# Where the single-block batch of a top MLP stands in a software-pipelined kernel: block 0 instead of block 6

**Profiler page.** One profiled execution on the slowest core, in us unless ns is written; L12 is line 12 of the kernel. 1 busy time (PEld: TensorE's weight loads), 2 busy tenths in 40 slices (PEclk: granted clock), 3 DMA queues, 4 the chain that ended last, 5 costly groups with the idle time before them and its releaser, 6 DMA issues.

```text
span 346.0 us, 7258 instructions
## 1 busy us (share of the span) xinstructions
PE 328.1 (95%) x2865; PEld 151.3 (44%) x2865; DVE 277.1 (80%) x408; ACT 161.9 (47%) x261; POOL 173.8 (50%) x174
## 2 busy tenths in 40 slices
PE   2879999989999999999999999999999999999976
PEld 2752333334334543453344544543343454545536
DVE  4785899789989971998899877985999486799811
ACT  1047336546563656447535754256545653144222
POOL 5777777777777787777777787720000000000000
PEclk9999999999999999999999999999999999999999
DMA  5951686999799967997999799957998778800000
GB/s 127 172 102 19 153 225 184 232 257 243 175 238 256 281 163 173 263 237 177 252 253 240 187 226 253 224 130 164 269 250 205 184 220 224 238 1 2 2 0 4
DMA packets 38709, 62.35 MB, mean 180 GB/s; under 512 B 11744, under 2 KB 16732, under 8 KB 38676
## 3 DMA queue, kind: packets, MB, share of 16 engines
q1 hardware_dynamic: 32046, 58.62, 68.8%
q0 software_dynamic: 5440, 1.40, 3.4%
q10 hardware_dynamic: 1190, 1.88, 2.1%
HBM read 28.94 MB, written 1.48 MB: 88 GB/s over the span
## 4 chain that ended last, share of the span: by engine, by line
PE 90%; DVE 3%; DMA 3%; ACT 2%; issue 2%; ACTq 0%; DVEq 0%
PE ps L923 47%; PE ps L907 9%; PE ps L881 4%; PE ps L960 4%; PE ps L993 4%; PE ps L1005 3%; PE ps L979 3%; PE ps L911 3%; PE ps L951 3%; PE ps L861 2%; DMA ta<-in_tbl_dram 2%; PE ps L841 2%; PE ps L850 1%; DVE prod L700 1%; PE ps L1014 1%
## 5 line engine op out<-in xcount | busy, mean ns | idle before, releaser
L406 POOL DMA_INDIRECT emb<-in_tbl_dram,ids_sb x170 | 173.6, 1021 | 53.9 <-issue 51.5
L923 PE MATMUL ps<-prod,w 128*64 128x512 f32 x768 | 183.9, 596 | 0.0
L700 DVE TENSOR_TENSOR prod<-ta,tb 128x512 f32<-128x512 f32 x240 | 149.8, 693 | 4.9 <-PE ps L923 4.7
L923 PEld LDWEIGHTS ps<-prod,w 128*64 128x64 f32 x768 | 53.4, 136 | 82.9 <-issue 58.5
L704 DVE TENSOR_TENSOR prod<-ta,tb 128x1024 f32<-128x1024 f32 x60 | 69.3, 1226 | 4.8 <-PE ps L923 4.8
L446 ACT ACTIVATE sq<-ps 128x1024 f32<-128x1024 f32 x40 | 40.7, 1024 | 18.9 <-PE ps L881 14.4
L907 PE MATMUL ps<-sq,w 128*64 128x512 f32 x128 | 33.7, 603 | 0.0
L710 DVE TENSOR_REDUCE z1h<-ps 128x32 f32<-128x512 f32 x16 | 11.0, 688 | 21.7 <-ACT x1s L471 21.5
L440 ACT ACTIVATE xp<-ps 72x1024 bf16<-72x1024 bf16 x15 | 14.5, 1015 | 21.9 <-PE ps L861 21.9
L503 ACT ACTIVATE gram<-ps 128x400 f32<-128x400 f32 x30 | 13.5, 500 | 19.4 <-PE ps L960 19.0
L881 PE MATMUL ps<-xp,sel 72*64 72x512 bf16 x128 | 20.1, 384 | 1.4 <-ACT x0c L452 0.8
(11 more groups left out here) (89 smaller groups left out, 256.1 us busy)
## 6 DMA issues: line engine op xcount, KB each, us to landing
ta<-x1s SPq DMA_DIRECT2D x120, 256.0 KB
tb<-x0d SPq DMA_DIRECT2D x45, 512.0 KB, 8.0
emb<-in_tbl_dram,ids_sb POOLq DMA_INDIRECT x170
x0d<-x0c ACTq DMA_DIRECT2D x15, 96.0 KB
w<-in_W_slots_dram SPq DMA_DIRECT2D x2, 384.0 KB, 8.7
wt<-in_W_top_dram SPq DMA_DIRECT2D x1, 512.0 KB
ta<-in_tbl_dram ACTq DMA_DIRECT2D x5, 78.1 KB
w<-in_W_tiles_dram SPq DMA_DIRECT2D x1, 384.0 KB, 9.7
```

What stands on the lines that cost most here:

```text
L406: pool.indirect_dma_start(emb[:, k % NEMB, f, :], None, t[f"tbl_{SLOTS[f]}"], bass.IndirectOffsetOnAxis(ap=ids_sb[:, F * k + f:F * k + f + ...
L700: nc.vector.tensor_tensor(prod[:, g % 2, j, cols], a0(i)[:, p, :] if u == 0 else ta[:, u % 2, i, cols], tb[:, u % 3, j, cols], ALU.mult).t ...
L923: ins = nc.tensor.matmul(ps[H * p:H * p + H, X2B + u % 2, :], w1[:, q, :], prod[:, g % 2, j, NH * p:NH * p + NH], start=q == 0, stop=q == ...
```

**Timings so far.**

| what | value |
|---|---|
| median of 3 runs | 348.63 us (348.6 to 348.99) |
| the profiled execution | 347.89 us, its span 346.0 us |
| TensorE (PE) busy | 328.1 us, 95% |
| VectorE (DVE) busy | 277.1 us, 80% |
| ScalarE (ACT) busy | 161.9 us, 47% |
| GpSimd (POOL) busy | 173.8 us, 50%, all in the first 235 us |
| chain that ended last | PE 90%, DVE 3%, DMA 3%, ACT 2% |
| granted TensorE clock | 1.00 |

**Task.**

```python
e = jnp.stack([tbl_f[ids[:, f]] for f in range(24)], axis=1)      # (1024, 24, 16)
Xk, outs = e, []
for W in (W0, W1, W2):                                            # 64 outputs each
    Wr = W.reshape(24, Xk.shape[1], 64)
    Xk = jnp.einsum('bfd,bhd,fho->bod', e, Xk, Wr)
    outs.append(Xk.sum(axis=2))
h = jnp.concatenate([*outs, dense_ctx], axis=1)                   # (1024, 208)
h = jnp.maximum(h @ W_top1 + b_top1, 0.0)                         # 512
h = jnp.maximum(h @ W_top2 + b_top2, 0.0)                         # 256
y = h @ W_top3                                                    # 1
```

**Patch.** The MLP batches are cut in another way. Each entry is the first block, the number of blocks and the base step.

```diff
-BATCHES = [(0, 2, 48), (2, 2, 96), (4, 2, 144), (6, 1, 168)]
+BATCHES = [(0, 1, 24), (1, 2, 72), (3, 2, 120), (5, 2, 168)]
 TAIL = (7, 1, None)
```

**Predicted.** TensorE was taken to bound the loop nearly everywhere; moved batches summed to zero, at best -0.8 us, with waits of 1 to 2 us in units 4-5 and about half in unit 2: 349.5 us, range 346.8 to 352.5.

**Effect.** The edit cost 0.95% of the run time.

The four executions of the changed kernel took 351.91, 352.81, 357.21 and 357.97 us; their median is 355.01 us, against 348.62 us before. They stand at two levels some 5 us apart, and the comparison on record, a ratio of 1.0095 (95% interval 1.0061 to 1.0129), is of the two lower ones. In two later sessions, on two chips, all eight executions took 357.4 us or more (ratios 1.0261, 1.024 to 1.0281, and 1.0258, 1.0222 to 1.0293). So the kernel became slower, by 1% at its best and by 2.6% where it stood at the upper level; why there are two levels is part of what follows.

A forecast was written before the change was run, and what follows sets the result against it.

The forecast's parts named there:

- units 4 and 5 running dry without their batch: Units 4-5 lose 11 us of batch; TensorE finds block 4's products missing at about 136 us, losing 1 to 2 us.
- the batches' work only trades places: MLP work in the loop neither grows nor shrinks; units 2-3 +5.7, 4-5 -11, 14-15 +5.3 us; sum zero, at best -0.8.
- the four parts given for a single batch: TensorE's work for a one-block batch: 1.63, 1.92, 1.8 and 0.6 us, put at about 5.7 us.
- block 4's last gather is issued near 134 us: The 98th gather, for block 4's embeddings, was estimated to be issued only near 134 us.
- that clock does not move: Block 4's gather times, near 134 us, stay fixed though units 4-5 would end some 5.5 us earlier.
- The 4.80 us gather: One long gather counted into the estimate for block 4, among gathers that follow each other at 1.25 us.
- follows VectorE: In units 4-5 TensorE, without its batch, follows VectorE until block 4 is turned, losing 1 to 2 us.
- Half a microsecond of waiting for VectorE's sum in unit 2: The first batch, now in unit 2, adds about half a microsecond of waiting for VectorE's sum.
- the MLP weights in time: MLP weights, issued from 70.8 us on, should have landed before step 29 (82 us).

The follow-up runs named there:

- both moves: The changed kernel with ScalarE's split of block 4 at step 59 and TensorE's turn of block 3 at step 71; ratio 1.0361, 360.58 to 361.77 us.

**Why the prediction was right in direction and too small.**

Forecast: 349.5 us (346.8 to 352.5), slower at even odds, as work that only changes place costs nothing and waits in units 4 and 5 lose 1 to 2 us. Measured: 351.9 and 352.8 us at a lower level, 357.2 and 358.0 us at an upper one. The main cause is one that the forecast named, units 4 and 5 running dry without their batch, but mis-sized: they gave back 5.7 of the batch's 11 us in the trace of 350.0 us, and 0.1 us in one of 356.9 us, where 9 to 10 us had been forecast. Two things took the rest: one of ScalarE's instructions stood too late in its order, so that TensorE stood still for 2.8 us (lower level), and one gather was held for 10.1 us behind an instruction of the moved batch, so that block 4 came late (upper level).

- **That the batches' work only trades places** was right. Units 2-3 grew by 5.4 us (forecast 5.7 less a few tenths), units 14-15 by 5.1 (5.3), and each other pair changed by 11.4 to 11.8 us in the way its batch went. With only the first batch put back where it had been, the other three in their new places, the kernel took 347.8 to 349.2 us, as before the change: neither the batch of two at the end nor the shifted batches behind unit 6 cost anything that stands out of the noise. A slip in the sum did no harm: the four parts given for a single batch add up to 5.95 us, not 5.7, by which units 14-15 gain 5.0 us.
- **That block 4's last gather is issued near 134 us and "that clock does not move"** is the step that failed, in both directions (the forecast took the gathers' times as fixed). By the count of GpSimd's rows it was issued at 130.0 us before the change, at 126.4 in the changed kernel where no gather was held, and at 135.3 where one was. Where none was held, block 4 was no limit: with ScalarE's split moved three steps ahead, ScalarE waited for the gathers until 130.4 us, and the changed kernel came to the split at 135.26 us on its own. The 4.80 us gather in the trace of before was counted in as if it were a property of the gathers; it belongs to the MLP batch beside it, and moved with the batch. In the changed kernel it stands in unit 2 (up to 10.1 us, at 88 us) instead of unit 4. That the 135.3 us of the upper level lie near the forecast's 134 is luck: another gather was held than the one that the estimate counted in.
- **The upper level (357 to 359 us) is that held gather.** In traces of 356.1 and 356.9 us the first gather behind VectorE's sum for the third layer took 10.1 us for 0.95; block 4's last gather was issued 8.9 us later than in the trace of 350.0 us and took longer to land (why stays open); ScalarE then waited 6.6 and 5.8 us for block 4, and TensorE 5.8 and 5.0 us for products. (The upper executions of the first session were not traced; that they are the same rests on their times.) Short pauses put into VectorE's next six products brought the gather to 1.28 us and all four executions to 352.5 to 354.6 us, where the changed kernel without them took 358.1 to 359.2 us on the same chip. In the trace of 350.0 us VectorE happened to pause 0.15 us for a load behind the sum, and the gather took 1.34 us; the traces with the split alone or TensorE's wait alone moved have such a pause too (0.69 and 0.60 us; the gather took 0.94 and 0.95). So which level an execution of the changed kernel takes hangs, as far as the traces go, on whether that load is still out when VectorE comes to it. What ends the hold is thereby shown. That the sum begins it rests on coincidence in the traces, though a close one: of the 21 sums that stand beside gathers in all eleven traces, VectorE went on without a pause behind 17. Sixteen of these were each followed by a gather of 4.2 to 12.3 us that ended 0.82 or 0.83 us after VectorE's next pause, and the seventeenth had the inserted pauses one product later. No other gather took over 1.6 us. The run without the sum had a pause of its own, so it doesn't show it by itself, and which property of the sum does it was not tested.
- **That TensorE "follows VectorE" for 1 to 2 us** was too small for the lower level (352 us), where units 4-5 kept 5.3 of the batch's 11 us. VectorE lost 3.46 us to ScalarE's split, which stood behind step 61 in ScalarE's order. It was late at unit 7's reduction by 2.82 us, for which TensorE waits at step 68 before it may go on, though products of three more steps were coming; and behind the standstill the granted clock fell from 1.00 to 0.50 (2.4 to 1.2 GHz) for some 3 us. Two variants of the changed kernel with the same 2.8 us standstill, one without the sum and one with the pauses, took 37.17 us for units 4-5 where the clock held, and 38.88 us where it fell: about 1.7 us for the clock. With TensorE's wait alone moved three steps back, VectorE still as late, units 4-5 took 34.4 us (and units 6-7 1.2 us more), and with the split alone moved ahead 34.6 us.
- **Half a microsecond of waiting for VectorE's sum in unit 2, and the MLP weights in time**, were of no account: TensorE's two waits for that sum add up to 0.8 us in the loop, as before, and no wait for the weights shows.

With both mended (the pauses, and the split three steps ahead) ten executions took 348.1 to 349.5 us, 0.9983 of the kernel before (0.9961 to 1.0006). Units 4-5 then gave back 9.3 us, as much as had been forecast. So these two are the loss as far as the noise lets it be seen, and the change as such is worth nothing clear of it either way. (In the one trace of that run the units add up to 1.0 us more than before, 258.4 for 257.4; the ten executions do not show it.)

**What to carry to other kernels.**

Work that keeps a busy engine filled is not free to move, even where its own time is the same in its new place: in this kernel a batch of MLP matmuls hid a wait of VectorE of 7.10 us, and where the batch was gone, what was left of that wait (3.46 us) reached TensorE as a standstill of 2.82 us. Before moving filler, look in the trace for long waits of the other engines that end under it, and ask what each hangs on: an instruction that stands late in another engine's order can be moved ahead, data that lands late cannot, and an instruction that waits for it, moved ahead, then stalls everything behind (360.6 to 361.8 us, where the changed kernel took 357.4 to 358.0 us, and once 365.9, on the same chip). A single long row in an otherwise even series is worth asking what ran beside it, before it is put into a sum as a fixed cost.

**What the runs showed of the hardware.**

- A gather issued from GpSimd can be held for as long as VectorE's instructions follow each other unbroken, and ends 0.82 us after VectorE stops (10.12 and 10.11 us behind sixteen products; 4.80 us in the kernel before). A very short stop is enough: with both moves, a gap of 0.09 us in VectorE's products ended a hold at 7.71 us. It is not every run of products: thirty of them without a break (18.7 us, in the trace of 350.0 us) left fourteen gathers at 0.94 or 0.95 us each; every gather of over 4 us was the first to begin behind the end of the sum that reads PSUM and SBUF, within 1.3 us of the sum's start.
- The Trainium skill (SBUF — State Buffer, section "Who interferes with whom") says that VectorE and GpSimd share one pair of SBUF ports as an exclusive lock, and that a DMA issued from GpSimd that VectorE seems to stall was starved of the port time in which GpSimd makes its descriptors. The held gathers, let go at a pause of VectorE, agree with that, though here the hold goes on over many instructions. The same section expects, by inference, that VectorE's two-input `tensor_tensor` does not hold up descriptors; the gathers beside plain products agree, the same products behind the sum do not (10.1 us for 0.95).
- Standing still for 2.8 us cost TensorE more than 2.8 us in two of three traces: its granted clock fell from 1.00 to 0.50 (2.4 to 1.2 GHz) 0.6 and 1.5 us after it resumed, and stayed there for 3.4 us. In the third, the run without the sum, it stayed at 1.00 through the loop behind an equal standstill. Behind the longer ones (5.0, 5.8 and 10.7 us) it fell before TensorE resumed, for 3.4, 6.8 and 13.7 us.
